# Padding the selection and spreading weights of a query/key norm to 128 by 128 in a fused two-layer transformer kernel

## What was changed

Both constant tables become 128 by 128 at the time of use, with zeros in the added columns and rows. The selection table is stored once, 142 columns wide, and a window of 128 columns that slides by 2 serves each head pair. The matmul of kr now writes 128 rows of its bank and not 48. The tile with the inverse roots gets 128 rows; rows 48 to 127 meet zero weights, and one VectorE memset in the first group gives them finite values. VectorE's other work and the number of matmuls stay as they were.

```diff
-    sel, spread = np.zeros((128, 8, 48), bfloat16), np.zeros((48, 8, 128), bfloat16)
-    for j in range(8):
-        for hh in range(2):
+    sel, spread = np.zeros((128, 142), bfloat16), np.zeros((128, 8, 128), bfloat16)
+    for hh in range(2):
+        sel[64 * hh:64 * hh + 64, [14 + hh, 46 + hh]] = 1.0
+        for j in range(8):
             for r in (2 * j + hh, 32 + 2 * j + hh):
-                sel[64 * hh:64 * hh + 64, j, r] = 1.0
                 spread[r, j, 64 * hh:64 * hh + 64] = 1.0
...
-    sel_d = din("sel", [128, 8, 48], BF16)
-    spread_d = din("spread", [48, 8, 128], BF16)
+    sel_d = din("sel", [128, 142], BF16)
+    spread_d = din("spread", [128, 8, 128], BF16)
...
-        sel = sbt("selb", [128, 384], BF16)
-        spread = sbt("spreadb", [48, 1024], BF16)
+        sel = sbt("selb", [128, 142], BF16)
+        spread = sbt("spreadb", [128, 1024], BF16)
...
-        rhl = prs[0:48, 6 * GW:7 * GW]
+        rhl = prs[:, 6 * GW:7 * GW]
...
-                    mm = t.matmul(ptf[0:48, off:off + w], sel[:, 48 * j:48 * j + 48], sq[n % 2][:, 0:w],
+                    mm = t.matmul(ptf[:, off:off + w], sel[:, 14 - 2 * j:142 - 2 * j], sq[n % 2][:, 0:w],
                                   start=(n == QK0[s.g]), stop=last)
...
-                        v.tensor_copy(out=rhl[:, 0:w], in_=y)
+                        if s.g == 0:
+                            v.memset(rhl, 0.0)
+                            v.drain()
+                        v.tensor_copy(out=rhl[0:48, 0:w], in_=y)
```

More of the change, by code:

```diff
@@ L831, in sync_program @@
                       (bob, bo_d[0:1, :].partition_broadcast(128)),
-                      (sel.rearrange("p (j r) -> p j r", j=8), sel_d),
+                      (sel, sel_d),
                       (spread.rearrange("p (j r) -> p j r", j=8), spread_d), (swapm, swap_d), (maskt, masks_d),
```

## The computation

```python
def l2norm(t):
    return t / jnp.clip(jnp.linalg.norm(t, axis=-1, keepdims=True), 1e-12)
...
def _layer(x, wqkv, qs, ksc, wo, lg, lb, w1, b1, w2, b2):
    b, n, _ = x.shape
    h = shift_token(x)
    qkv = h @ wqkv
    q, k, v = jnp.split(qkv, 3, axis=-1)
    to_heads = lambda t: t.reshape(b, n, HEADS, DIM_HEAD).transpose(0, 2, 1, 3)   # 8 heads of 64
    q, k, v = (to_heads(q), to_heads(k), to_heads(v))
    q = l2norm(q) * qs
    k = l2norm(k) * ksc
    q, k = rotary_xpos(q, k)
    o = local_attention(q, k, v)
    o = o.transpose(0, 2, 1, 3).reshape(b, n, INNER)
    x = x + o @ wo
    ...                                       # h = layernorm(shift_token(x))
    h = h @ w1 + b1
    a, g = jnp.split(h, 2, axis=-1)
    h = a * jax.nn.gelu(g, approximate=False)
    x = x + h @ w2 + b2
    return x
```

## Baseline

| what | value |
| --- | --- |
| time, median of 3 runs | 2217.37 us (2212.14 to 2336.15) |
| time of the profiled execution | 2214.61 us |
| its span on the slowest core (core 0) | 2213.1 us, the other cores 2194.8 to 2209.7 us |
| mean granted TensorE clock of core 0 | 0.947 |
| PE (matmul) busy | 1955.1 us (88%), 13112 instructions |
| DVE (VectorE) busy | 1240.7 us (56%) |
| ACT (ScalarE) busy | 849.8 us (38%) |
| the chain that ended last | PE 68%, DMA 13%, DVE 7%, issue 4% |

### One profiled run, no edit

One profiled execution on the slowest core, in us unless ns is written; L12 is line 12 of the kernel. 1 busy time (PEld: TensorE's weight loads), 2 busy tenths in 40 slices (PEclk: granted clock), 3 DMA queues, 4 the chain that ended last, 5 costly groups with the idle time before them and its releaser, 6 DMA issues.

```text
span 2213.1 us, 41810 instructions; the slowest of 8 cores (2194.8 to 2213.1 us)
## 1 busy us (share of the span) xinstructions
PE 1955.1 (88%) x13112; PEld 1058.1 (48%) x13112; DVE 1240.7 (56%) x2261; ACT 849.8 (38%) x1775; POOL 422.2 (19%) x454
## 2 busy tenths in 40 slices
PE   3479995668998989999999997898999989999897
PEld 2134442244554555555555554454554545545453
DVE  6648883764554565465555652555555565555621
ACT  3224553254254253452543533424334243342420
POOL 0035751000021020120201201113022130221303
PEclk8579997878999999999999999999999999999989
DMA  9777996574685794745737758869385693856852
GB/s 237 191 174 152 168 157 131 115 130 137 186 132 138 208 156 139 193 128 184 171 104 203 166 159 182 242 209 197 112 223 146 202 210 120 222 149 206 171 176 91
DMA packets 206499, 371.56 MB, mean 168 GB/s; under 512 B 103929, under 2 KB 124025, under 8 KB 204176
## 3 DMA queue, kind: packets, MB, share of 16 engines
q1 hardware_dynamic: 184592, 259.76, 42.7%
q0 software_dynamic: 21696, 109.13, 25.6%
HBM read 341.50 MB, written 86.57 MB: 193 GB/s over the span
## 4 chain that ended last, share of the span: by engine, by line
PE 68%; DMA 13%; DVE 7%; issue 4%; SPq 3%; ACT 2%; DVEq 2%; POOL 0%; ACTq 0%; POOLq 0%
PE pg L1351 31%; PE pg L1364 8%; PE pa L1225 5%; DMA pr<-pr 4%; PE pa L1183 4%; DMA xin<-xf_sp 3%; PE pg L1204 3%; PE pa L1260 3%; DMA wqkvb<-xs 3%; PE pa L1319 2%; SPq L878 2%; PE pa L1271 2%; DMA x_sp<-rs 2%; DVE small L1714 1%; PE pt L1283 1%
## 5 line engine op out<-in xcount | busy, mean ns | idle before, releaser
L1351 PE MATMUL pg<-hT,w1r 128*128 128x384 bf16 (+1 forms) x4224 | 706.4, 326 | 1.3 <-DMA w1r<-w1b_sp 0.9
L1351 PEld LDWEIGHTS pg<-hT,w1r 128*128 128x128 bf16 x4224 | 408.6, 98 | 282.7 <-issue 19.2
L1364 PE MATMUL pg<-w2s,ms 128*128 128x512 bf16 (+1 forms) x1628 | 439.6, 382 | 8.8 <-DVE ms L1803 8.8
L1803 DVE SCALAR_TENSOR_TENSOR ms<-pg,small,gl 128x384 bf16<-128x384 f32 (+1 forms) x264 | 163.2, 618 | 361.9 <-PE pg L1351 361.9
L1475 ACT ACTIVATE pr<-pa,small 128x640 bf16<-128x640 f32 (+5 forms) x296 | 223.0, 753 | 316.1 <-DVE small L1714 278.8
L1505 ACT ACTIVATE gl<-pg,small 128x384 bf16<-128x384 f32 (+1 forms) x264 | 153.3, 581 | 489.6 <-PE pg L1351 489.5
L1714 DVE TENSOR_REDUCE small<-pa 128x1 f32<-128x640 f32 (+5 forms) x296 | 227.3, 769 | 142.3 <-PE pa L1274 140.9
L1074 POOL TENSOR_TENSOR rs<-rs,b2b 128x512 f32<-128x512 f32 (+1 forms) x74 | 93.9, 1271 | 555.4 <-DMA rs<-mid_sp 554.5
L1364 PEld LDWEIGHTS pg<-w2s,ms 128*128 128x128 bf16 (+1 forms) x1628 | 130.3, 98 | 83.1 <-issue 15.2
L1225 PE MATMUL pa<-xTb,wqkvb 128*128 128x384 bf16 (+1 forms) x800 | 144.5, 325 | 0.5
L1271 PE MATMUL pa<-kring,qz 128*128 128x128 bf16 (+4 forms) x640 | 127.1, 287 | 13.7 <-ACT pr L1475 11.1
(11 more groups left out here) (171 smaller groups left out, 2447.5 us busy)
## 6 DMA issues: line engine op xcount, KB each, us to landing
w1r<-w1b_sp SPq DMA_DIRECT2D x264, 512.0 KB, 4.4
w1b_sp<-w POOLq DMA_DIRECT2D x14, 1536.0 KB, 16.7
mid_sp<-xin POOLq DMA_DIRECT2D x72, 256.0 KB, 4.4
rs<-mid_sp SPq DMA_DIRECT2D x72, 256.0 KB, 5.2
wqkvb<-xs SPq DMA_DIRECT2D x32, 512.0 KB, 9.9
x2r<-xs SPq DMA_DIRECT2D x22, 512.0 KB, 16.8
xf_sp<-x2r POOLq DMA_DIRECT2D x18, 512.0 KB, 14.8
xTb<-xT_sp SPq DMA_DIRECT2D x24, 384.0 KB, 6.7
```

Of the source, the lines that this page charges most:

```text
L1351: mm = t.matmul(pg[:, 512 * q:512 * q + w], w1r[n % RW1][:, 1024 * q + 128 * c:1024 * q + 128 * c + 128], hT[:, 388 * c + c0:388 * c + c0 ...
L1364: mm = t.matmul(pg[0:X.m, 512 * hf:512 * hf + 512], ms[:, 388 * j + q0:388 * j + q0 + X.m], w2s[:, DIM * j + 512 * hf:DIM * j + 512 * hf + ...
L1803: v.scalar_tensor_tensor(out=ms[:, c0:c0 + w], in0=pg[:, 512:512 + w], scalar=b1[l][:, NJ + i:NJ + i + 1], in1=gl[n % 2][:, 0:w], op0=OP.a ...
```

## Measured

Run time went down by 0.74%.

| | before | changed |
| --- | --- | --- |
| median | 2212.98 us | 2203.90 us |
| the runs that the ratio uses | 2212.14 to 2217.37 us | 2190.86 to 2203.90 us |
| ratio | | 0.9926, 95% interval 0.9906 to 0.9945 |
| time of the profiled execution | 2214.61 us | 2197.74 us |
| its slowest core (core 0 in both) | 2213.1 us | 2196.2 us |

The kernel got 0.74% faster, about 16 us, where 29 were forecast. (The medians also hold runs in which one die, or both, had a lower clock; the ratio leaves them out.)

The account below looks back on a forecast made before the run. The prediction took TensorE to set the pace where the change acts. Savings of 19.4 us (kr) and 9.7 us (kn), 29 us, plus a fifth of 6.6 us, were to bring 2214.6 us to about 2185 us, between 2175 and 2206.

Parts of the forecast that it names:

- The cost at a change of shape: TensorE's chain of waits: about 0.11 us at each change between full and narrow weights, gone with all weights 128 by 128.
- How much of it lies on the path: Among w1 steps: 0.22 us for each of 88 kr steps (19.4 us) and 44 kn pairs (9.7 us), 29 us.
- a loss of this kind, where a group ends: Where a group ends and attention waits for other engines, some of the saving may be lost; no size given.
- The part ahead of the groups: 20 kr steps and 10 kn pairs ahead could give 6.6 us more; waiting for other engines too, a fifth counted.
- The clock: Denser TensorE granted 0.92, not 0.95: some 49 us lost against 29 saved, ending near 2235 us; no separate chance given.

Follow-up runs that it names:

- changed again: The changed kernel, unaltered, run once more against many runs of the kernel before on one chip: 0.9922 of its time (0.9891 to 0.9953).

## Review

### Why the gain was real and smaller than forecast

The main cause of the outcome is the shape of the weights on TensorE, shown by putting the shapes alone back: with all tables, loads and tiles of the changed kernel but 48 columns and rows in its matmuls, it took 1.0012 (0.9986 to 1.0038) of the time before, while with 128 it took 0.9926 and, when compared again, 0.9922. Below, kr is the step that sums squares with the selection table and then swaps halves, and a kn pair is two spreading matmuls in a row. A w1 stretch is the time from the first to the last of the 22 w1 steps of a group of tokens, and a handover the time from there to the next group's first w1 step, in which attention passes its result to the feed-forward.

**The cost at a change of shape: right.** The prediction read from the chain of waits that a 384-column matmul adds 0.16 us, but 0.27 where the weights go from 128 by 128 to a narrow table or back, so 0.22 for each kr step and for each pair of kn, and said that full weights would take all of this away. They did: in the same stretch of the chain these pieces became 0.16, and w1 behind a pair went from 2.71 to 2.60. With only the selection weights at 128 a group's w1 stretch fell from 64.87 to 63.78 us (five kr steps at 0.22), with only the spreading weights to 64.23 (three pairs at 0.21), with both to 63.15.

**What makes the cost, which the prediction left open.** It isn't the length of the narrow load, which takes 99 ns where a full one takes 98. The load side stood idle ahead of 105 of 108 loads of the 48-column table, and ahead of 7 once it had 128: next to a change between 48 and 128 the load isn't taken ahead of the matmul before it, but starts together with its own matmul (both at 1997.60 us in the kernel before). With 96 columns and rows the load took 123 ns, yet the load side again stood idle ahead of 7 only, the matmuls of kr and kn in the w1 stretch followed at 0.16 us, and that stretch was 63.15 us, as with 128. So the edge is between 48 and 96, and padding all the way to 128 isn't what it takes. The Trainium skill says in TensorEngine Tiling (Array Packing), Key Properties, that a change of tiling mode drains TensorE. Under Available Configurations of the same page the Trainium skill lists tiles of 32, 64 and 128 rows or columns. If 48 is run as a tile of 64 and 96 as the full array, the measured 0.11 us at each edge for 48, and none for 96, agrees with that; no row shows the mode or the drain as such, so this reason is argued and not shown. The Trainium skill ties the fast weight load to 128 weights in TensorE: Matmul & The Clock Gate, Weight-path perf modes. The 123 ns load of 96 columns against 98 ns for 128 agrees with that. The longer load cost nothing here, since it was taken ahead.

**How much of it lies on the path: the step that was too large.** The prediction took 88 kr steps and 44 pairs as lying among w1 steps, where TensorE sets the pace, and added up 29 us. Among the w1 steps there are only 5 kr steps and 4 pairs of kn per group, 55 and 44 in all. Of the pairs, three in four count; in the fourth the second matmul waits for VectorE to free a bank, and adds 0.29 us. That is 1.7 us a group; summed over the eleven groups the w1 stretches fell from 713.8 to 695.6 us (mean over the cores), 18.2 us. The other 33 kr steps lie ahead of a group's first w1 step, in the handovers, and there one in three counts: the three handovers that repeat most exactly were 78.68, 79.02 and 80.31 us with narrow weights and 78.46, 78.80 and 80.06 with full ones, 0.22 to 0.25 us and not 0.66. The second kr step is hidden behind VectorE, and behind the third w1 now waits 0.21 us for ScalarE to write its input. If the other handovers are like these, 33 kr steps give 2.5 us and not 7.3. The prediction had named a loss of this kind, where a group ends, but gave it no price. With full weights only outside the w1 steps and in one kr step of each group among them, the kernel took 0.9969 of the time before, 7 us less, of which that one step is 2.4.

**The part ahead of the groups: not told apart from what was counted.** A fifth of 6.6 us was counted. Over the four traces with both weights full there (changed, changed again, 96, 128 only outside) the mean from the start to the first w1 step is 530.5 us, over the two with both narrow (before, and the changed kernel with narrow shapes) 533.8. The cores differ by 6 us and more among themselves in this part, so 1 us and 3 us aren't told apart.

**The slowest core: not in the prediction.** The sum was made for one core. Its parts, 18.2 + 2.5 + 1 to 3, make 22 to 24 us, and the mean over the cores fell by 21.9 us in the first pair of profiled executions and by 22.1 in the runs of the second comparison. In the latter the slowest core fell only by 17.4 us: it stood 8.7 us above the mean of the cores before and 13.4 after. The cause stays open, and part of it may be chance. The kernel before stood at 8.7 in one comparison and at 10.6 in the other, single runs of the changed kernel at 8.6 to 24.7, and with 96 columns and rows the slowest core was 9.4 us above the mean and fell by 24.6 us where the mean fell by 23.5 (three runs). The run with everything but the shapes had 12.1 us between mean and slowest, where the kernel before had 10.6 beside it, too close to tell whether the rest of the change (tile places, table loads, memset) widens the spread. Nor is it ruled out that this rest costs up to 8 us, the upper end of 1.0012's interval.

**The clock: right that it wouldn't fall to 0.92.** The way in which the kernel might have ended slower was a granted clock of 0.92 on a denser TensorE. The mean over the cores was 0.9479, beside 0.9487 before, and 1.00 in the densest stretch of either kernel.

### What to carry to other kernels

In the chain of waits, compare what a matmul adds beside one of its own shape with what it adds beside another; here the difference was 0.11 us at every edge between 48 and 128 rows or columns, and zeros in the table took it away at the price of one memset and a larger table. Before multiplying such a saving, count places by stretch: where TensorE stayed busy on both sides of the step it arrived whole (0.22 of 0.22 for a kr step among the w1 steps), while in a handover each piece had to be followed to the next wait (0.22 of 0.66). And when the time is that of the slowest of eight cores, hold a sum for one core against the mean over the cores: the distance from there to the slowest was between 8.7 and 13.4 us in sets of seven and more runs here, a difference of 4.7 us beside a gain of 22.

### What was not expected of the hardware

- A weight load of 128 rows by 96 columns took 123 ns, longer than one of 128 by 128 (98 ns) or 128 by 48 (99 ns). With matmuls of 384 columns around it the w1 stretch was the same as with 128, 63.15 us.
- The edge costs the same on either side of a narrow matmul: 0.27 us for the narrow one, and 0.27 us for the full one behind it. Two narrow ones of the same shape in a row are 0.16 us apart.
- With new tables, tile places and a memset, and every matmul as before, three handovers that repeat within 0.1 us between most cores moved by -0.34, +0.31 and +0.37 us. Which of these did it was not tried.
